# Attention over 16 heads: another order of the DRAM scratch through which q and k are redistributed

**Profile.** One profiled execution on the slowest core, in us unless ns is written; L12 is line 12 of the kernel. 1 busy time (PEld: TensorE's weight loads), 2 busy tenths in 40 slices (PEclk: granted clock), 3 DMA queues, 4 the chain that ended last, 5 costly groups with the idle time before them and its releaser, 6 DMA issues. The chain is left out here.

```text
span 1526.7 us, 38700 instructions
## 1 busy us (share of the span) xinstructions
PE 1296.9 (85%) x13108; PEld 1022.7 (67%) x13108; DVE 942.1 (62%) x2172; ACT 942.0 (62%) x1899; POOL 693.0 (45%) x544
## 2 busy tenths in 40 slices
PE   0379899877999935899897569998899999999997
PEld 0157777764666623767676546665688888888886
DVE  9357888876666743878777865555344444444443
ACT  2257788835777723767666456665466666666664
POOL 6248878803555532767657327700122322223222
PEclk9979999968999966999999579999899999999998
DMA  7354654207100006345640139976778778788782
GB/s 221 68 112 102 131 103 113 45 1 227 47 0 0 1 17 117 77 75 102 99 74 3 56 129 315 321 238 211 252 222 237 237 219 246 218 239 239 226 243 66
DMA packets 127933, 215.64 MB, mean 141 GB/s; under 512 B 19108, under 2 KB 108902, under 8 KB 115815
## 3 DMA queue, kind: packets, MB, share of 16 engines
q1 hardware_dynamic: 110240, 197.28, 45.5%
q0 software_dynamic: 14304, 16.93, 5.8%
q10 hardware_dynamic: 3304, 0.30, 0.2%
HBM read 149.14 MB, written 66.89 MB: 141 GB/s over the span
## 5 line engine op out<-in xcount | busy, mean ns | idle before, releaser
L434 POOL TENSOR_TENSOR att_p_lo<-att_p_f,att_p_hi 128x512 f16<-128x512 f32 x256 | 289.4, 1157 | 104.8 <-ACT att_p_hi L700 104.1
L1668 POOL DMA_INDIRECT out<-exp_y,exp_dest x78 | 120.9, 1550 | 329.6 <-issue 292.8
L1749 ACT ACTIVATE exp_h_f<-exp_hid,exp_b 128x256 f32<-128x256 f32 x312 | 147.8, 474 | 160.9 <-PE exp_hid L265 129.1
L1798 DVE TENSOR_TENSOR exp_h_lo<-exp_h_f,exp_h_hi 128x256 f16<-128x256 f32 x312 | 129.7, 426 | 165.6 <-ACT exp_h_hi L1751 165.6
L699 ACT ACTIVATE att_p_f<-att_score_t 128x512 f32<-128x512 f32 x256 | 156.6, 612 | 63.4 <-PE att_score_t L542 58.8
L797 DVE TENSOR_REDUCE att_neg_mx<-att_score 128x4 f32<-128x512 f32 x256 | 165.8, 678 | 41.2 <-PE att_score L526 40.8
L263 PE MATMUL exp_hid<-exp_xt_hi,exp_w 128*128 128x256 f16 x624 | 170.9, 274 | 1.8 <-DMA exp_w<-w_split 1.8
L265 PE MATMUL exp_hid<-exp_xt_hi,exp_w 128*128 128x256 f16 x624 | 171.0, 274 | 0.0
L264 PE MATMUL exp_hid<-exp_xt_lo,exp_w 128*128 128x256 f16 x624 | 170.9, 274 | 0.0
L263 PE MATMUL exp_out<-exp_w,exp_h_hi 128*128 128x256 f16 x624 | 170.6, 273 | 0.3 <-DVE exp_h_lo L1798 0.2
L264 PE MATMUL exp_out<-exp_w,exp_h_hi 128*128 128x256 f16 x624 | 170.2, 273 | 0.0
(11 more groups left out here) (267 smaller groups left out, 3784.2 us busy)
## 6 DMA issues: line engine op xcount, KB each, us to landing
exp_w<-w_split SPq DMA_DIRECT2D x78, 1024.0 KB, 5.2
qk<-att_qk SPq DMA_DIRECT2D x32, 512.0 KB, 3.2
disp_raw<-L_w SPq DMA_DIRECT2D x16, 1024.0 KB, 8.6
w_split<-disp_cut SPq DMA_DIRECT2D x16, 1024.0 KB, 5.3
early_q_st<-qk SPq DMA_DIRECT2D x96, 128.0 KB, 5.0
att_k_st<-qk SPq DMA_DIRECT2D x48, 256.0 KB, 7.9
sorted<-ffn_blank SPq DMA_DIRECT2D x1, 10140.0 KB, 33.8
exp_xg<-sorted SPq DMA_DIRECT2D x39, 260.0 KB, 3.6
```

Source lines behind the costliest of these rows:

```text
L434: nc.gpsimd.tensor_tensor(p_lo[:, bi % 2, j, :], p_f[:, j, :], p_hi[:, bi % 2, j, :], ALU.subtract).then_inc(plo_done, 1)
L1749: nc.scalar.activation(h_f[:, f % SLOTS, :], hid[f % SLOTS][:, 0:TILE], ACT.Gelu_apprx_tanh, bias=b1[par][:, f:f + 1])
L1798: nc.vector.tensor_tensor(h_lo[:, f % SLOTS, :], h_f[:, f % SLOTS, :], h_hi[:, f % SLOTS, :], ALU.subtract)\
```

**Timings so far.**

| | before |
|---|---|
| time, median of 3 runs | 1533.04 us |
| the profiled execution's own time / its span | 1528.53 us / 1526.7 us |
| TensorE matmul busy | 1296.9 us (85%) |
| VectorE busy | 942.1 us (62%) |
| ScalarE busy | 942.0 us (62%) |
| GpSimd busy | 693.0 us (45%) |
| mean granted TensorE clock | 0.926 of full speed |
| moved by DMA | 127,933 packets, 215.64 MB |
| of these packets under 2 KB | 108,902 |
| q1 (SyncE's hardware queue) | 110,240 packets, 197.28 MB, 45.5% of 16 engines |

**Reference program.**

```python
def _L1_xattn_ref(q, k, v, Wq, bq, Wk, bk, Wv, bv, Wo, bo):   # layer 0: no q/k/v biases, a key mask
    qh = (q @ Wq.T + bq).reshape(B, S, H, Hd).transpose(0, 2, 1, 3)   # H = 16 heads of Hd = 16
    kh = (k @ Wk.T + bk).reshape(B, S, H, Hd).transpose(0, 2, 1, 3)
    vh = (v @ Wv.T + bv).reshape(B, S, H, Hd).transpose(0, 2, 1, 3)
    scores = jnp.einsum('bhqd,bhkd->bhqk', qh, kh) / jnp.sqrt(jnp.float32(Hd))
    attn = jax.nn.softmax(scores, axis=-1)
    out = jnp.einsum('bhqk,bhkd->bhqd', attn, vh)
    out = out.transpose(0, 2, 1, 3).reshape(B, S, D)
    return out @ Wo.T + bo

x = x + jnp.tanh(g_xattn[0]) * _L0_xattn_ref(_layernorm(x), ctx, ctx, mask, ...)
...
x = x + jnp.tanh(g_xattn[1]) * _L1_xattn_ref(_layernorm(x), ctx, ctx, ...)
```

**Modification.** The scratch gets the order (buffer, q or k, head row, part, c, quad, token). `keep` writes it in four transfers of 32 partitions each, so its semaphore counts four times as far. A row of a placement is then one run of 8 KB in DRAM. `q_st` holds the even and the odd heads apart, so that the destination of a row is one run too; the maxima `neg_mx` and the row of maxima take the same order of heads. No byte is added or left out.

```diff
-    k.q_st = [a.sb(f"q_st{i}", [KROWS + 2, KT, QUADS, 2, GT], F16) for i in range(2)]
+    k.q_st = [a.sb(f"q_st{i}", [KROWS + 2, 2, KT, QUADS, GT], F16) for i in range(2)]
...
-        neg_mx = a.sb("neg_mx", [P, 2, H], F32)
+        neg_mx = a.sb("neg_mx", [P, 2, 2, H // 2], F32)
...
                     hold(sp, work_done, FILLS * g + 4 + 2 * which, k.held[0])
-                    sp.dma_start(t["qk"][par, which].rearrange("s c p n -> p (s c) n"),
-                                 qk[:, which].rearrange("p s c n -> p (s c) n")).then_inc(kept[which], 16)
+                    for quad in range(QUADS):
+                        sp.dma_start(t["qk"][par, which, :, :, :, quad, :].rearrange("d s c n -> d (s c) n"),
+                                     qk[32 * quad:32 * quad + 32, which].rearrange("d s c n -> d (s c) n"))\
+                            .then_inc(kept[which], 16)
...
-                    hold(sp, kept[0], 16 * (g + 1), k.held[0])
+                    hold(sp, kept[0], 16 * QUADS * (g + 1), k.held[0])
                     hold(sp, st_full, 16 * (g - 1), k.held[0])
                     for part, s in enumerate((0, 0, 1)):
-                        src = t["qk"][par, 0, s].rearrange("c (q o d) n -> o d (c q) n", q=QUADS, o=2)
                         for odd in range(2):
                             row = 32 * part + DK * odd
-                            sp.dma_start(q_st[par][row:row + DK, :, :, odd, :].rearrange("d c q n -> d (c q) n"),
-                                         src[odd]).then_inc(placed[par], 16)
+                            sp.dma_start(q_st[par][row:row + DK, odd].rearrange("d c q n -> d (c q n)"),
+                                         t["qk"][par, 0, DK * odd:DK * odd + DK, s].rearrange("d c q n -> d (c q n)"))\
+                                .then_inc(placed[par], 16)
...
-                    hold(sp, kept[1], 16 * (2 * h + par + 1), k.held[0])
+                    hold(sp, kept[1], 16 * QUADS * (2 * h + par + 1), k.held[0])
                     for part, s in enumerate((0, 1, 0)):
-                        sp.dma_start(k_st[par][32 * part:32 * part + 32].rearrange("d c q n -> d (c q) n"),
-                                     t["qk"][par, 1, s].rearrange("c (q d) n -> d (c q) n", q=QUADS))\
+                        sp.dma_start(k_st[par][32 * part:32 * part + 32].rearrange("d c q n -> d (c q n)"),
+                                     t["qk"][par, 1, :, s].rearrange("d c q n -> d (c q n)"))\
                             .then_inc(placed[par], 16)
...
-                                                  q_st[par][0:SCORE, c, quad, odd, bi * S:(bi + 1) * S],
+                                                  q_st[par][0:SCORE, odd, c, quad, bi * S:(bi + 1) * S],
...
-                                                  q_st[par][:, c, quad, :, bi * S:(bi + 1) * S],
+                                                  q_st[par][:, :, c, quad, bi * S:(bi + 1) * S],
...
-                        wait_pos(act, kept[which], 16 * g)
+                        wait_pos(act, kept[which], 16 * QUADS * g)
...
                     act.dma_start(q_st[par][ROWS - 1:ROWS, :, :, :, bi * S:(bi + 1) * S]
-                                  .rearrange("r c q o n -> r (c q o) n"), rows[:, bi % 2, :])\
+                                  .rearrange("r o c q n -> r (o c q) n"), rows[:, bi % 2, :])\
                         .then_inc(row_in[bi % 2], 16)
...
-                        nc.vector.tensor_reduce(neg_mx[:, bi % 2, 4 * j:4 * j + 4],
-                                                score[j % 2][:].rearrange("p (i s) -> p i s", i=4), AX, ALU.max,
+                        nc.vector.tensor_reduce(neg_mx[:, bi % 2, :, 2 * j:2 * j + 2].rearrange("p o q -> p q o"),
+                                                score[j % 2][:].rearrange("p (q o s) -> p q o s", q=2, o=2), AX, ALU.max,
                                                 negate=True).then_inc(s_max, 1)
...
-    t["qk"] = nc.dram_tensor("qk", (2, 2, 2, KT, P, GT), F16).ap()
+    t["qk"] = nc.dram_tensor("qk", (2, 2, 32, 2, KT, QUADS, GT), F16).ap()
```

More of the change, by code:

```diff
@@ L605, in turn_max @@
                     wait_pos(pe, o_done, n - 2)
-                    nc.tensor.transpose(av[0:H, 3 * S:4 * S], neg_mx[:, bi % 2, :], k.ident[:])\
+                    nc.tensor.transpose(av[0:H, 3 * S:4 * S], neg_mx[:, bi % 2].rearrange("p o q -> p (o q)"), k.ident[:])\
                         .then_inc(mx_full, 1)
```

**Forecast.** The prediction took TensorE to set the pace in layer 0's attention. About 7 us from the layer starts and 7 us from shorter row waits made 14 us: 1533 - 14 = 1519 us, between 1504 and 1538 us.

**Outcome.** Slower: a run takes 0.66% more time than it did.

The changed kernel takes 1543.05 us (median of 6 runs, 1539.01 to 1546.18) against 1532.61 us before, a ratio of 1.0066 with a 95% interval of 1.005 to 1.0083. It is slower, by less than 1%. The execution profiled after took 1546.18 us and has a span of 1544.4 us, 17.7 us more than the span before; that is the slowest of its runs beside one of the faster ones of before, so the difference between the two traces overstates the median's 10.4 us.

A forecast was written before the change was run, and what follows sets the result against it.

The forecast's parts named there:

- TensorE sets the pace, and in the loop the placements act only through the row transfers: Layer 0's attention, 85 to 290 us: TensorE busy 184.75 of 205 us; steady-loop placements, not waited for, share DMA engines with rows.
- Runs of 8 KB land at the rate of the experts' weights, 4 us sooner for k and 2 us for q: Start of each layer: k's three 256 KB transfers take about 3.9 us, 4.0 less; q's placements about 2 us less.
- Six more issues at 0.4 us cost 2.3 us, at the start of a layer: SyncE's queue: added issues give back 2.3 us, leaving a gain of 3.7 us a layer, about 7 us for two.
- The waits for rows of maxima shrink by a third, with the backlog in front of the rows: TensorE's 40.2 us of row waits over both layers fall by 13 us, of which 7 us counts toward the time.
- The other side: rows queue behind runs of 8 KB, 1558 us: Half a microsecond more on each of 64 rows, less the start's gain: about 25 us; slower by over 0.2%: chance 0.21.

**Why the prediction was wrong.**

The change took 1543.05 us instead of 1532.61, where 1519 was forecast. The main cause of the measured outcome: the four writes of k keep SyncE 2.3 us longer before it issues the nine placements, so that in layer 0 this burst starts about 9.5 instead of 7.0 us behind a group's first row of maxima (a transfer of 4 KB on ScalarE's queue, one for each of the group's four sequences). One row then lands behind nearly the whole burst (up to 8.7 us after its issue), TensorE stops up to 5.0 us at once and goes on at half clock, and a group takes 31.2 instead of 28.2 us. A plain delay of SyncE by 1.9 us in layer 0 of the kernel before, with no other edit, does the same to that layer: 251 us with TensorE busy 214.76, where the changed kernel has 250 and 214.86 and the kernel before 231 and 202.87. With it the kernel took 1552.04 us, 1.2% more. In layer 1 the old start, 6.0 us behind the first row, was already a bad one and the new one at 8.1 us is slightly better: that layer takes 3 us less, which is part of why the change costs only 0.66%.

- *TensorE sets the pace, and in the loop the placements act only through the row transfers.* This held in the main. In layer 0 of the changed kernel TensorE waits 24.0 us for rows (19.5 before). For k it waits 14.4 us at the start and, what the forecast ruled out, 3.3 us in three waits in the loop, where there were none.
- *Runs of 8 KB land at the rate of the experts' weights, 4 us sooner for k and 2 us for q.* This is the step that failed first. k landed 1.4 us sooner after its issue (6.5 instead of 7.9, median) and q 0.5 (4.5 instead of 5.0), and not for the long runs: with four writes, a short delay and runs of 1 KB the medians are 6.6 and 4.4 us. The weights fill 128 partitions, a placement 16 or 32. In both kernels 16 rows of 128 KB follow each other about 1.0 us apart and 32 rows of 256 KB about 1.1 us: a packet of 1 KB to 16 rows took 134 ns, one of 8 KB 1033 ns. With k placed in halves of 16 rows a half took 0.9 us. The rate hangs on the rows that a transfer fills, and the change leaves these as they were. The Trainium skill ("SBUF — State Buffer", "Door 1: The DMA port swizzle") says that the partitions of a transfer decide how many memory ports it reaches, and gives 104 GB/s for partitions 0 to 15 and 189 for 0 to 31, measured at 1 MiB; the trace agrees in kind, at higher rates, with 127 GB/s in a window of q's placements and 217 in one mostly of k's.
- *Six more issues at 0.4 us cost 2.3 us, at the start of a layer.* The size was off, since each of the four writes took 0.60 us of SyncE, and the starts got worse by 1.6 and 0.9 us instead of better by 3.7 (k awaited 14.4 us in layer 0 and 13.7 in layer 1, instead of 12.8 in each). The larger miss is the place: the forecast charged the issues to the two starts and took them to be free in the loop. There they move the whole burst, 2.5 us in layer 0.
- *The waits for rows of maxima shrink by a third, with the backlog in front of the rows.* The backlog did not shrink, and these waits grew from 40.2 to 44.9 us. Beside their sum, their division counts: with SyncE delayed by about 1.0 us in each group of layer 1 of the kernel before, that layer's row waits were 15.8 us in 14 pieces instead of 20.6 us in 10, the granted clock over four of its groups (651.6 to 764.4 us) was 1.00, where the first of them had 0.89 before, and the kernel took 1516.51 us. Short stops are not safe in themselves: with four writes of 1 KB runs and a short delay, TensorE stopped for at most 1.75 us at once in a group of layer 0, but was busy only 2.9 us of 6 (168 to 174 us), and then had a granted clock of 0.50 for 6 us all the same.
- *The other side: rows queue behind runs of 8 KB, 1558 us.* The transfers that suffer were named rightly, but not the reason: with runs of 1 KB and nearly the same timing of issues the kernel was 0.57% slower, against 0.66% for the change. Nor did each of the four writes land later than the one had: 2.4 us after its issue, against 3.2. The added wait was not spread over 64 rows; the median row lands sooner than before (2.3 instead of 3.0 us) and one row in a group of layer 0 much later.
- The forecast had no term for the clock. In layer 0 it is the larger part: 12.0 us of busy time for the same matmuls, beside 7.0 us of idle time.

What stays open: whether the long runs are worth anything with the placements at the best start, as they were compared with short ones only at the late one, and how the change would do with writes that keep SyncE no longer than one did. One write from 128 partitions to the reordered scratch (1628.57 us) could not show it, because it landed 9.4 to 10.5 us after its issue and held up the issues behind it.

**What to carry to other kernels.**

A burst of transfers is not hidden because nothing waits for it: find the small transfers that share the DMA engines, and ask at which of them the burst arrives. Before cutting the burst, move it: a delay of about 1 us in SyncE's program in one layer was worth 1.0% here, and one of 1.9 us in the other cost 1.2%. Before carrying a rate over from one transfer to another, compare the partitions that they fill.

**What the runs showed of the hardware.**

- A small transfer on ScalarE's queue waited for what SyncE's queue had issued before it. A row of 4 KB landed 1.7 us after its issue in a quiet stretch and 8.7 us after it behind eight placements: it was issued at 166.24 us, 15 of its 16 packets started between 172.9 and 173.3 us, and the last packet of the placements started at 173.9 us.
- Run length mattered little to transfers into 16 rows: a packet of eight times the bytes took 7.7 times as long (134 and 1033 ns).
- A stop of TensorE costs more than its length. After 5.0 us without a matmul it ran at a granted clock of 0.50 to 0.54 for about 6 us.
- Delaying SyncE by about 1.0 us with empty semaphore increments in each group of layer 1 made the kernel faster, 1516.51 instead of 1531.82 us.
- The kernel before varies from 1523.65 to 1539.08 us over the runs beside the experiments.
